# A graph network on one core: filter tables loaded beside the last node tiles, and sorted rows summed into two accumulators

**Profile.** One profiled execution on the slowest core, in us unless ns is written; L12 is line 12 of the kernel. 1 busy time (PEld: TensorE's weight loads), 2 busy tenths in 40 slices (PEclk: granted clock), 3 DMA queues, 4 the chain that ended last, 5 costly groups with the idle time before them and its releaser, 6 DMA issues. The chain is left out here.

```text
span 4573.6 us, 99807 instructions
## 1 busy us (share of the span) xinstructions
PE 3385.4 (74%) x23396; PEld 2823.0 (62%) x23396; DVE 2845.2 (62%) x7939; ACT 1637.2 (36%) x2837; POOL 3239.8 (71%) x3402
## 2 busy tenths in 40 slices
PE   6667777777677777677667676677689888888876
PEld 5666666666566666666556666566555566666664
DVE  5677665656466666666445555555544577777776
ACT  3232232322223323233223223332365565655613
POOL 6777777777677777777677777777577777777720
PEclk8898898899798998998888888888865799999999
DMA  8777777776677777777555555555433566666763
GB/s 257 168 187 185 182 186 185 186 186 176 150 180 182 186 187 181 185 184 184 143 145 152 152 150 152 151 151 151 123 90 92 139 170 166 173 167 167 171 160 98
DMA packets 730807, 752.43 MB, mean 165 GB/s; under 512 B 124399, under 2 KB 632328, under 8 KB 730590
## 3 DMA queue, kind: packets, MB, share of 16 engines
q0 software_dynamic: 146432, 382.32, 30.9%
q1 hardware_dynamic: 474398, 315.72, 29.7%
q10 hardware_dynamic: 109888, 53.39, 4.1%
HBM read 584.33 MB, written 166.72 MB: 164 GB/s over the span
## 5 line engine op out<-in xcount | busy, mean ns | idle before, releaser
L730 POOL DMA_INDIRECT G<-B_table,idx x2496 | 2382.2, 954 | 813.3 <-issue 724.0
L1083 PE MATMUL PO<-hot,M 128*128 128x126 f32 x9984 | 1463.4, 308 | 101.6 <-ACT M L910 98.7
L1083 PEld LDWEIGHTS PO<-hot,M 128*128 128x128 f32 x9984 | 1385.6, 222 | 191.5 <-ACT M L910 131.0
L1786 DVE TENSOR_TENSOR M<-PX,G 128x1024 f32<-128x1024 f32 x624 | 763.5, 1224 | 930.9 <-DMA G<-B_table,idx 852.3
L910 ACT ACTIVATE M<-M 128x1024 f32<-128x1024 f32 x624 | 659.6, 1057 | 1904.7 <-DVE M L1786 1898.4
L733 POOL DMA_INDIRECT sorted_messages<-G,idx x832 | 806.8, 970 | 284.2 <-issue 215.3
L1103 PE MATMUL PX<-A,hotT 126*128 126x256 bf16 x2496 | 421.9, 296 | 369.5 <-DVE M L1786 339.6
L1103 PEld LDWEIGHTS PX<-A,hotT 126*128 126x128 bf16 x2496 | 238.3, 104 | 457.9 <-issue 306.2
L1354 PE MATMUL PT<-M,hT 128*128 128x128 f32 x2496 | 365.1, 293 | 113.0 <-DVE agg L2110 80.6
L1354 PEld LDWEIGHTS PT<-M,hT 128*128 128x128 f32 x2496 | 316.1, 199 | 159.4 <-issue 66.1
L1749 DVE TENSOR_SCALAR hotT<-rel,node_of 126x512 bf16<-126x512 bf16 x834 | 315.5, 378 | 23.7 <-PE PO L1335 14.1
(11 more groups left out here) (255 smaller groups left out, 3670.8 us busy)
## 6 DMA issues: line engine op xcount, KB each, us to landing
rel<-relative_targets SPq DMA_DIRECT2D x834, 126.0 KB
hT<-sorted_messages SPq DMA_DIRECT2D x312, 258.0 KB
sorted_messages<-inv ACTq DMA_DIRECT2D x404, 129.0 KB
G<-B_table,idx POOLq DMA_INDIRECT x2496
A<-A_table SPq DMA_DIRECT2D x624, 63.0 KB
A_table<-node_w SPq DMA_DIRECT2D x96, 192.0 KB
sorted_messages<-G,idx POOLq DMA_INDIRECT x832
B_table<-node_w SPq DMA_DIRECT2D x96, 128.0 KB
```

Of the source, the lines that this page charges most:

```text
L730: pool.indirect_dma_start(out=G[:, u, j * H:(j + 1) * H], out_offset=None, in_=B_d[l][:, :], in_offset=at).then_inc(s_G[u], 16)
L1083: mm = pe.matmul(PO[:, s, h * WIN3:(h + 1) * WIN3].rearrange("p (r w) -> p r w", r=3), M[:, s, j * H + h * P:j * H + (h + 1) * P], hot[:, ...
L1786: dve.tensor_tensor(out=M[:, u % 2, :], in0=PX[:, 0:2, :].rearrange("p b f -> p (b f)"), in1=G[:, u, :], op=ALU.add).then_inc(s_add, 1)
```

**Old kernel.**

| what | before |
|---|---|
| time, median of 3 runs (lowest to highest) | 4578.47 us (4574.04 to 4581.03) |
| the profiled execution | 4575.36 us, its span 4573.6 us |
| busy share of the span: PE, DVE, ACT, POOL | 74%, 62%, 36%, 71% |
| first scatter of POOL L733, where the last filter rows are stored | 3320.70 us; 3302.73 us |
| stretch of the tail, 4395 to 4510 us: PE, DVE busy | 82.34 us, 86.42 us of 115 |
| the same stretch: granted clock, DMA share, rate | 1.00, 0.65, 163 GB/s |
| one round of six units in the tail (DVE L2094 at 4436.57 and again at 4446.10) | 9.53 us |
| output stage, 4514 to 4573 us: PE, DVE, ACT busy | 35.28 us, 37.99 us, 42.10 us of 59 |

**Task.**

```python
x = _layernorm(x + graph_net(x, src, dst, ...))      # three layers of messages, sums by dst, node MLPs
h = x @ W_in2f                                        # the filter rows, [6250, 128]
Wij = ssp(f_ij @ W_f1 + b_f1) @ W_f2 + b_f2           # ssp(t) = softplus(t) - log 2;  f_ij is [106250, 20]
Wij = Wij * rcut_ij[:, None]
x_ij = h[idx_j] * Wij                                 # idx_i is src, idx_j is dst: the edges come sorted by idx_j
agg = segment_sum(x_ij, idx_i, num_segments=6250)     # sums in the other order
out = ssp(agg @ W_o1 + b_o1) @ W_o2 + b_o2
x = _layernorm(x + out)
```

**Change tried.**

- The loads of `fbuf`, of the cutoff table (`rcut_t`) and of the table of places (`loc_place_b`) are issued beside the last two node tiles of layer 3 (`first_filter_loads`). `fbuf` and two more buffers move from `agg` to a free part of `hT`. PE waits for the last filter rows only behind the first two hidden products. ACT loads its table of functions between two steps of the last node tiles.
- The first half of each sum goes to `agg[:, 0]` and the second to `agg[:, 1]`, so the second addition no longer waits for the first. ACT zeroes both planes in layer 3 too, and the first product of the output stage has two matmuls for each chunk, one for each plane.
- In the tail, six PSUM rooms (`last_bank`) take the place of two, DVE adds three units behind its building of `hot128` instead of two, and the addresses are loaded for three units at a time.

```diff
@@ -55,6 +55,7 @@
 SUMS = HALVES // 2
 SPARE = HALVES
 LAG = PART_ROUNDS + 1
+THREE = SLOTS // 2
 BEHIND = 5
 LOOPED = ROUNDS - BEHIND
 assert LOOPED == NB - 2 and NB <= CHUNKS * CT
@@ -224,18 +225,20 @@
         ends_last = [ends, ends2][(NB - 1).bit_length() % 2 - 1]
 
         taken[0] = 0
-        zone = agg[:, 1:3, :].rearrange("p a n -> p (a n)")
-        part = lambda n, dt=F32: part_of(zone, n, dt)
-        fbuf = part(UNROLL * GROUP)[0:RBF, :].rearrange("p (s e) -> p s e", s=UNROLL)
-        a_b, e_b, l_b = part(GROUP), part(GROUP), part(GROUP)
+        part = lambda n, dt=F32: part_of(agg[:, 2, :], n, dt)
+        at_f = SLOTS * TILES * ROW
+        fbuf = hT[0:RBF, at_f:at_f + UNROLL * GROUP].rearrange("p (s e) -> p s e", s=UNROLL)
+        a_b, xj_far = (hT[:, at_f + k * GROUP:at_f + (k + 1) * GROUP] for k in (UNROLL, UNROLL + 1))
+        e_b, l_b = part(GROUP), part(GROUP)
         sp_b = part(2 * GROUP).rearrange("p (s e) -> p s e", s=2)
         xj_b = part(2 * GROUP).rearrange("p (s e) -> p s e", s=2)
-        xj_far = part(GROUP)
         rcut_t = part(TABLE)
         loc_place_b = part(2 * EDGE_TILES)
         loc_f, place_i = loc_place_b[:, 0:EDGE_TILES], loc_place_b[:, EDGE_TILES:].bitcast(I32)
         iota_t = part(P)
-        node_base = part(HALVES, I32)
+        assert at_f + (UNROLL + 1) * GROUP <= (NB - 2) * P and taken[0] <= (NB - 2) * P
+        node_base = agg[:, 2, NPAD - HALVES:].bitcast(I32)
+        assert taken[0] <= NPAD - HALVES
 
         rows = G[:, :, 0:TILES * ROW].rearrange("p u (t w) -> p u t w", w=ROW)
         sorted_rows = hT[:, 0:SLOTS * TILES * ROW].rearrange("p (u t w) -> p u t w", u=SLOTS, w=ROW)
@@ -247,6 +250,7 @@
         PO = ps("PO", [P, 2, 512])
         PT = ps("PT", [P, 2, 512])
         tab_bank = [PO, PT]
+        last_bank = [PX[:, 2, :], PX[:, 3, :], PX[:, 0, :], PX[:, 1, :], PT[:, 0, :], PT[:, 1, :]]
         NodeWork = namedtuple("NodeWork", "z_p u_p v_p pr_p A_p B_p x1T_p hf_p h_n m_n share_n x_n u_n A3_n B_n H3_n x1T_n x1_n moments_n std_n rstd_n st_n")
 
         def node_work(words, small, U_bank, A_bank, B_bank):
@@ -493,6 +497,22 @@
                     if stores and u == 2:
                         store_A_rows(l, i - BEHIND - 2)
 
+            def load_f(i, u):
+                g = i * UNROLL + u
+                if isinstance(g, int) and g >= UNROLL:
+                    sp.wait_ge(s_Z, g - UNROLL + 1)
+                sp.dma_start(fbuf[:, u, :], fT[:, bass.ds(g * GROUP, GROUP)]).then_inc(s_f[u], 16)
+
+            def first_filter_loads():
+
+                sp.wait_ge(N.u, (LAYERS - 1) * NB + NB - 2)
+                for u in range(UNROLL):
+                    load_f(0, u)
+                sp.wait_ge(N.mean, (LAYERS - 1) * NB + NB - 2)
+                sp.dma_start(rcut_t, rcut).then_inc(s_rcut, 16)
+                sp.wait_ge(s_spill, 32)
+                sp.dma_start(loc_place_b, route_d).then_inc(s_back, 16)
+
             def load_window(l, g, u):
                 c = l * GROUPS + g
                 if not (isinstance(c, int) and c < 2):
@@ -560,6 +580,7 @@
                             with sp.Fori(1, NB, 1) as t:
                                 load_x_rows(t)
                                 store_filter_rows(t - 1)
+                            first_filter_loads()
                             store_filter_rows(NB - 1)
                     with sp.Else():
                         edge_loads(l, BEHIND)
@@ -580,25 +601,15 @@
                                 store_filter_rows(i - BEHIND - 2)
                             load_x_rows(NB - 2)
                             load_x_rows(NB - 1, last_work)
-                            for t in range(LOOPED - 2, NB - 1):
-                                store_filter_rows(t)
+                            store_filter_rows(LOOPED - 2)
+                            store_filter_rows(LOOPED - 1)
+                            first_filter_loads()
+                            store_filter_rows(NB - 2)
                             store_filter_rows(NB - 1, last_work)
                     if l == 1:
                         sp.wait_ge(s_place, 3)
                         sp.dma_start(route_d, loc_place).then_inc(s_spill, 16)
                         sp.dma_start(base_d, node_base_r[0:1, :]).then_inc(s_spill, 16)
-
-                sp.wait_ge(N.mean, LAYERS * NB)
-                sp.wait_ge(N.zero, LAYERS * NB)
-                sp.dma_start(rcut_t, rcut).then_inc(s_rcut, 16)
-                sp.wait_ge(s_spill, 32)
-                sp.dma_start(loc_place_b, route_d).then_inc(s_back, 16)
-                sp.dma_start(node_base[0:1, :], base_d).then_inc(s_back, 16)
-                def load_f(i, u):
-                    g = i * UNROLL + u
-                    if isinstance(g, int) and g >= UNROLL:
-                        sp.wait_ge(s_Z, g - UNROLL + 1)
-                    sp.dma_start(fbuf[:, u, :], fT[:, bass.ds(g * GROUP, GROUP)]).then_inc(s_f[u], 16)
 
                 sp.wait_ge(s_hst, 16 * NB)
                 with sp.If(any_outside(sp)):
@@ -631,9 +642,10 @@
                                 load_rows(i - LAG, k)
 
                 for u in range(UNROLL):
-                    load_f(0, u)
                     load_window(LAYERS, u, u)
                     load_rel(u + 2, (u + 2) % UNROLL)
+                sp.wait_ge(N.mean, LAYERS * NB)
+                sp.dma_start(node_base[0:1, :], base_d).then_inc(s_spill, 16)
                 with sp.Fori(1, LAG, 1) as i:
                     filter_loads(i)
                 sp.wait_ge(s_clear, 16 * CLEARS)
@@ -794,8 +806,7 @@
 
             def zero_sums(l, t):
                 act.wait_ge(N.z, l * NB + t + 1)
-                planes = 2 if l < LAYERS - 1 else 1
-                act.activation(agg[:, 0:planes, node_tile(t)], zeros[:, 0:1].unsqueeze(1).to_broadcast([P, planes, P]),
+                act.activation(agg[:, 0:2, node_tile(t)], zeros[:, 0:1].unsqueeze(1).to_broadcast([P, 2, P]),
                                ACT.Copy).then_inc(N.zero, 1)
 
             def hidden_relu(l, t, w=work):
@@ -889,7 +900,10 @@
                     second_filter_rows(a - 1)
                     zero_sums(l, b)
                     hidden_relu(l, b, last_work)
-                    for step in (deviation, turned_rows, first_filter_rows, second_filter_rows):
+                    deviation(a)
+                    deviation(b, last_work)
+                    act.preload_act_table_set("natural_log_exp_and_others")
+                    for step in (turned_rows, first_filter_rows, second_filter_rows):
                         step(a)
                         step(b, last_work)
 
@@ -968,11 +982,11 @@
                     node_whole(l, 0)
                     with act.Fori(1, NB, 1) as t:
                         node_whole(l, t)
+                    if l == LAYERS - 1:
+                        act.preload_act_table_set("natural_log_exp_and_others")
                 with act.Else():
                     rest_of_layer(l, nodes=True)
                     node_rest(l)
-
-            act.preload_act_table_set("natural_log_exp_and_others")
 
             def softplus_parts(c, s):
 
@@ -1315,8 +1329,6 @@
                 pe.matmul(PX[:, s, :], wf1[:, :], fbuf[:, u4, :], start=True, stop=True).then_inc(s_Z, 1)
 
 
-            pe.wait_ge(s_hlo, NB)
-
             def filter_step(i, u):
                 g = i * UNROLL + u
                 c = LAYERS * GROUPS + g
@@ -1324,6 +1336,8 @@
                     hidden(g + 1, 0, 0, i + 1)
                 else:
                     hidden(g + 1, (u + 1) % 2, u + 1, i)
+                if isinstance(g, int) and g < 1:
+                    pe.wait_ge(s_hlo, NB)
 
                 pe.wait_ge(s_hotT, c + 1)
                 pe.wait_ge(s_win[u], (LAYERS * (GROUPS // UNROLL) + i + 1) * 16)
@@ -1349,6 +1363,7 @@
                 g = r * SLOTS + u
                 pe.wait_ge(s_hot128, g + 1)
                 if not (isinstance(g, int) and g < 2):
+                    pe.wait_ge(s_half, g - 1)
                     pe.wait_ge(s_acc1, g - 1)
                 for j in range(TILES):
                     mm = pe.matmul(PT[:, u % 2, j // 2 * P:(j // 2 + 1) * P], sorted_rows[:, u, j, 0:D],
@@ -1371,18 +1386,33 @@
                 filter_round(i, i - LAG)
             for k in sums_at[UNROLL - 1]:
                 sum_sorted(ROUNDS - LAG - 1, k)
+            pe.wait_ge(s_prod, GROUPS)
+            pe.wait_ge(s_sp, GROUPS + 1)
+
+            def sum_last(r, u):
+
+                g = r * SLOTS + u
+                pe.wait_ge(s_hot128, g + 1)
+                pe.wait_ge(s_half, g - SLOTS + 1)
+                pe.wait_ge(s_acc1, g - SLOTS + 1)
+                for j in range(TILES):
+                    mm = pe.matmul(last_bank[u][:, j // 2 * P:(j // 2 + 1) * P], sorted_rows[:, u, j, 0:D],
+                                   hot128[:, u % 3, j, :], start=(j % 2 == 0), stop=(j % 2 == 1))
+                mm.then_inc(s_seg1, 1)
+
```

(56 more changed lines are left out.)

**Effect.** The edit saved 0.5% of the run time.

| what | before | after |
|---|---|---|
| time, median (lowest to highest) of 5 runs each | 4578.47 us (4574.04 to 4581.79) | 4554.15 us (4550.64 to 4559.59) |
| ratio, 95% interval | | 0.995 (0.9939 to 0.9961) |
| span of the profiled execution | 4573.6 us | 4557.8 us |
| GpSimd idle ahead of its first scatter | 27.86 us | 21.66 us |
| first to last scatter | 3320.70 to 4382.9: 1062.2 us | 3319.96 to 4381.9: 1061.9 us |

The kernel became 24.3 us faster by the medians. The two profiled executions differ by 15.8 us: in the one of after, the work ahead of the changed stretches ended 5.5 us later (GpSimd's last instruction ahead of the scatters ended at 3298.30 us instead of 3292.84; in the six kernels further down it ended between 3292.3 and 3302.3 us, so this spread says nothing of the change).

What follows compares the result with a forecast made beforehand. POOL was to pace the scatters (about 1062 us), DVE to bound the tail, PE the output stage. 4578.5 - 6.5 - 25.6 + 11.2 gave about 4558 us, between 4546 and 4571.

Steps and rivals of the forecast that it cites:

- the forecast sum: Whole kernel: 6.5 us gained at the start, 25.6 us in the tail, 11.2 us lost in the output stage.
- The tail's sum: Tail: 1.28 us a unit instead of 1.46, 7.7 us a round instead of 9.53; 14 times 1.83, 25.6 us gained.
- the stall at each round's start: Tail: DVE's stall as each round of six units begins, to be ended by more rooms; no size of its own.
- PE and the row loads: Tail: PE needs 1.13 us a unit; loads of 258 KB go from 65% of DMA's time to 80%.
- The start: Start of the filter stage: earlier tables and data bring the first scatter sooner, 6.5 us gained that survive the scatters.
- The clock time given for the first scatter: Start of the filter stage: window issued at about 3306.8, landing near 3308.5, some 5 us of work, first scatter near 3314.
- The output stage: Output stage: chain wholly on PE; a second plane doubles the first product's 0.86 us a chunk, 13 times, 11.2 us lost.
- The slower way: Tail: rows land too late, near 1.55 us a unit; start gains only 3 us; about 4584 us; chance of slower 0.04.

**Why the prediction was right, and where its steps were not.**

- **The main cause.** The time was forecast at 4558 us and measured at 4554.15, 24.3 us below before. Most of the gain is the tail: from the last scatter to the output stage's first matmul it takes 106.7 us instead of 132.2. What makes it is that the second addition of each unit no longer waits for the first: with the two accumulators alone put on the old tail, it took 113.8 us, 18.4 us less; with six rooms and grouped addresses but one accumulator, it took 132.7 us, nothing gained (one accumulator with six rooms and ungrouped addresses was not run). Rooms, the distance of three units and the grouped loads together add the last 7 us (6 when after was run again and its tail took 107.7 us), and only beside the two accumulators. By the stretches the change is worth 21 us, and the forecast sum was 20.6; the further 3 us of the medians lie within their interval.
- **The tail's sum was met, its inside was not.** 25.6 us were forecast for it, as 14 rounds of 1.83 us less, and 25.6 us came, by two errors that cancel, which is luck. A round became 2.05 us shorter (7.48 us), not 1.83. But only 13 rounds lie behind the load of the last scattered rows, for which VectorE waits once in both kernels (4.50 us before, 5.40 us after); 13 times 2.05 is 26.7 us, and the remaining 1.1 us are lost at the ends of the tail. Nor is a round what the prediction had. It said that the rooms would end the stall at each round's start, and spread 1.28 us evenly over the units. In fact five units of six take 0.99 to 1.17 us, and VectorE is idle for 1.24 us once a round, behind a load of six addresses that takes up to 1.43 us where two had taken 0.53. With two addresses loaded for each unit that idle time was gone, and the tail took 108.3 us. The address load as an idle time of its own was missing from the forecast.
- **PE and the row loads.** 1.13 us a unit was forecast for PE and is what the matmuls take, and 1.22 with the handing over from unit to unit. It came to bound most of a round only in the kernel with the old tail and two accumulators (8.02 us a round). Behind the one wait for the last scattered rows, the row loads did not get in the way: the DMA share rose from 0.66 to 0.82 between 4400 and 4480 us (80% was forecast), at 213 GB/s instead of 167.
- **The start.** 6.5 us were forecast; the idle time ahead of the first scatter fell by 6.2 us, and with only the start put back as it was it is 5.3 us longer than in after. The loads, PE's wait and ScalarE's table load were moved together, and their shares were not told apart. That the 832 scatters take 1062 us, whatever the change does beside them, held in every run (1061 to 1064 us), so the early start came through to the tail. The clock time given for the first scatter, 3314 us, was missed (3319.96), since the layers ahead ended 5.5 us later in that execution. Inside the 6.5 us two steps were off and made up for each other in part: the window of filter rows was issued 3.4 us after the last store of rows, sooner than the 4.1 us that the forecast had kept from before; and from its landing to the first scatter 6.5 us passed (3313.50 to 3319.96), not some 5, as VectorE works on the second group in between and there waits 1.50 us for ScalarE.
- **The output stage.** Its chain lies on PE, and a second plane costs there: forecast 11.2 us, measured 10.7 in the profiled execution and 9.6 to 9.7 in the five further runs that kept the second plane (68.1 or 68.2 us against 58.5). The term was sized by 0.86 us a chunk; the period grew from 2.67 to 3.47 us, by 0.80, as PE's short waits for ScalarE and VectorE went away. The 1.1 us that the profiled execution took beyond that are the clock: its first matmuls ran at a granted clock of 0.63, a mixture of the levels of 1.2 and 2.4 GHz, the next at 0.75, and the rest at 1.00. The view by stretches of after:

```profile
4484.00:4488.60 4.60, 2.14 (x19) 1.90 (x17) 2.76 (x11) 0.00 (x0) 0.00 (x0) 1.00 0.00 0
4488.60:4491.60 3.00, 3.00 (x5) 1.34 (x6) 0.00 (x0) 0.00 (x0) 0.00 (x0) 0.63 0.00 0
4491.60:4494.00 2.40, 2.40 (x5) 1.03 (x5) 0.00 (x0) 2.34 (x4) 0.00 (x0) 0.75 0.00 0
...
4500.00:4530.00 30.00, 30.00 (x120) 17.33 (x120) 19.10 (x53) 20.49 (x35) 0.00 (x0) 1.00 0.00 1
```

  (Columns: stretch, its length, busy time of PE, of its weight loads, of VectorE, ScalarE and GpSimd, granted clock, DMA share, GB/s.)

  The idle time in front of them, 2.38 us, does not explain the low clock by itself. The same eight matmuls in this execution of after (first line) and in the second run of after (second line), where the clock stayed at 1.00 behind an idle time of the same length:

```profile
4488.60 5.37 PE L1413 MATMUL PX<-agg,wo 128*128 128x512 f32 x8 [2.38 <-DVE agg L2155]
```

```profile
4493.07 3.67 PE L1413 MATMUL PX<-agg,wo 128*128 128x512 f32 x8 [2.38 <-DVE agg L2155]
```

  What lowered the clock in the one and not in the other is not shown.
- **The slower way** that was named, row loads that come too late for a hot matrix built three units ahead, did not come about: VectorE waited for a row load only once, for the last scattered rows, and in no run behind that.

**What to carry to other kernels.**

Where two small operations of one engine follow each other and the second waits for the first, count the time from start to start with and without the wait: here 0.42 and 0.20 us, 84 times. Give the second its own accumulator, and look at once where the two are added up: here that took back 10 of 25.6 us, on the engine that bounded the next stage. Here more buffers helped only beside the second accumulator, when VectorE, which frees them, was no longer held up itself; test such parts of a change one by one, as their gains don't add up (taking out the second accumulator cost 26.0 us of the tail, taking out four of the six rooms 17.9, and all of the change together had brought 25.6).

**What the runs showed of the hardware.**

- **A wait between two operations of VectorE is not free.** Two additions of 128x128 float32 (one operand in PSUM) that last 0.28 us each start 0.20 us apart without a wait and 0.41 to 0.42 us with one on the first's end. The wait and the shared accumulator were always taken out or put back together; but with both in place the chain has, between the two starts, the first addition of 0.30 us and then 0.13 us of VectorE's own sequencer and of issue, which is the wait. The Trainium skill, page "VectorE: DVE Perf Modes", section "The DRAIN you can't avoid", reports eight copies that took the same time with and without semaphores between them, and the page's section "Rules for kernel authors" says to keep down the number of operations, not of semaphores; for these additions the measurement says otherwise, and it decides. The section "Two Vector instructions with no wait between them" of the same page has an instruction that isn't held start before the one in front of it has finished; the trace agrees, with 0.20 us from start to start at a length of 0.28 us.
- **Loading addresses into VectorE's registers is slow and is paid in the instruction stream.** Two addresses from SBUF took 0.53 us, six took about 0.81 us or 1.41 to 1.43 us. What makes the two lengths of the same load was not found. From two to six that is 0.07 or 0.22 us for each further address. The Trainium skill, page "Runtime: NRT & Kernel Launch", section "Instruction fetch mechanics", has about 0.2 us a register for loads of an engine's registers; the 0.22 us of the longer length agree with that, the 0.07 us of the shorter do not.
- **A wait can also uncover address work.** In the kernel with one accumulator, where the wait between the additions is back, the step behind the second address load of a round grew from 0.77 to 1.10 us although the load had not changed (0.80 to 1.43 us in both).
- **The releaser that is named can be wrong.** "1.24 <-PE PT" stood in the timeline where the chain had a load by VectorE's own sequencer, and loading fewer addresses took that idle time away.
